# A delta-rule attention layer on one core: the block diagonal of the k by k probabilities as a step of its own, a third stack of keys, and k by k work placed earlier

## The edit

The k by k probabilities on the block diagonal become a step of their own, `kdiag`, one PSUM slot per batch; `blocks` now waits for that step, and `kprobs` makes the blocks beside the diagonal alone, in four groups. There is a third stack of keys (and a fourth buffer of values and of row factors). Queries are loaded in a separate step, `qload`. The order of steps is written anew: projections, k by k scores and `kdiag` of later batches stand one or two batches earlier, and `den` and `blocks` of the next batch follow `inverse` directly.

```diff
+KP = 4
+NK = 3
...
+def later_blocks(g):
+
+    return {0: (0,), 1: (1, 6), 2: (2, 5), 3: (3, 4)}[g]
...

-    o += [("requant", 0), ("gate", 2, 0)] + keys_then_queries(0) + [("vproj", 0), ("requant", 1), ("gate", 2, 1)]
-    o += keys_then_queries(1) + [("vproj", 1), ("requant", 2), ("requant", 3)]
-    o += groups("kscores", 1, 0) + [("kmax", 1, 0)] + groups("scores", 1, 0)[:4] + groups("kprobs", 1, 0)
-    o += [("den", 0), ("blocks", 0)]
-    o += groups("scores", 1, 0)[4:] + [("minus", 1, 0), ("max", 1, 0)] + groups("kscores", 1, 1) + [("kmax", 1, 1), ("gate", 2, 2)]
-    o += groups("probs", 1, 0) + groups("kprobs", 1, 1)
-
-    behind = [[("proj", 1, 2, 1), ("split", 1, 2, 1)], [("proj", 1, 2, 0), ("split", 1, 2, 0)], [("vproj", 2)]]
+    o += [("requant", 0), ("gate", 2, 0)] + keys_then_queries(0) + [("qload", 0), ("vproj", 0), ("requant", 1), ("gate", 2, 1)]
+    o += keys_then_queries(1) + [("qload", 1), ("vproj", 1), ("requant", 2), ("requant", 3), ("gate", 2, 2)]
+    o += groups("kscores", 1, 0) + [("kmax", 1, 0)] + groups("scores", 1, 0)[:4] + [("kdiag", 0), ("den", 0), ("blocks", 0)]
+    o += groups("kprobs", 1, 0) + groups("scores", 1, 0)[4:] + [("minus", 1, 0), ("max", 1, 0)]
+    o += groups("kscores", 1, 1) + [("kmax", 1, 1)] + keys_then_queries(2)
+    o += groups("probs", 1, 0) + [("qload", 2), ("kdiag", 1)] + groups("kprobs", 1, 1) + [("vproj", 2)]
+
+    def one_each(steps):
+        return [[step] for step in steps]
+
+    def queries(b):
+        return one_each(groups("scores", 1, b)) + [[("minus", 1, b), ("max", 1, b)]]
+
+    def out(b):
+        return [[("oT", 1, b)], [("wo", 1, b), ("gate", 3, b)]]
+
+    p1, p2, p3 = (one_each(groups("probs", 1, b)) for b in range(1, B))
+    ahead = [queries(1) + one_each(groups("kscores", 1, 2)) + [[("kmax", 1, 2)], [("gate", 2, 3)], [("proj", 1, 3, 1), ("split", 1, 3, 1)],
+                                                             [("proj", 1, 3, 0), ("split", 1, 3, 0)], [("vproj", 3)], [("kdiag", 2)]],
+             [[("otr", 1, 0)]] + p1[:3] + [[("oT", 1, 0)]] + p1[3:6] + out(0)[1:] + p1[6:] + [[("qload", 3)]]
+             + one_each(groups("kscores", 1, 3)) + [[("kmax", 1, 3)]] + queries(2)[:4] + [[("kdiag", 3)]] + queries(2)[4:],
+             [[("otr", 1, 1)]] + p2[:3] + [[("oT", 1, 1)]] + p2[3:6] + out(1)[1:] + p2[6:] + queries(3),
+             [[("otr", 1, 2)]] + p3[:3] + [[("oT", 1, 2)]] + p3[3:6] + out(2)[1:] + p3[6:]]
     for b in range(B):

-        solve = [[("inverse", b), ("solve", b, 0, 0), ("solve", b, 0, 1)]]
+        solve = [[("inverse", b)] + ([("den", b + 1), ("blocks", b + 1)] if b + 1 < B else []) + [("solve", b, 0, 0), ("solve", b, 0, 1)]]
         for s in range(1, NS):
             solve += [[(kind, b, s - (kind == "update"), half) for half in range(2)] for kind in ("update", "solve")]
-        ahead = behind
-        later = [[g] for g in groups("scores", 1, b + 1)] if b + 1 < B else []
-        if later:
-            later[-1] += [("minus", 1, b + 1), ("max", 1, b + 1)]
...
-                later.insert(2 * i + 2, [g])
-            later.append([("kmax", 1, b + 2)])
-        ahead += later
-        if b + 1 < B:
...
-            behind += [[g] for g in groups("probs", 1, b + 1)[6:]]
-    o += sum(behind, [])
...
     for step in order:
-        chain = step[0] in ("inverse", "update", "solve")
+        chain = step[0] in ("inverse", "update", "solve", "den", "blocks")
         if step[0] == "inverse":
             solving = True
         if solving and not chain:
             if step[0:2] == ("gate", 2):
                 o.append(step)
+                continue
+            if step[0] == "minus" or step[0] == "kscores" and step[3] == KG - 1:
+                o += held + [step]
+                held = []
                 continue
             if ring_of(step) and any(ring_of(h) for h in held):
                 o += held
...
-        if chain and step[-1] == 1 or not solving:
+        if step[0] in ("update", "solve") and step[-1] == 1 or not solving:
...
         nbias = take(NS * Q4)
+        stack["k", 2] = take(H * T // 2).bitcast(BF16).rearrange("p (h t) -> p h t", h=H)
...
-                            wait_pe(sp, ("probs", 0, b + 2, NG - 1))
...
+                            wait_pe(sp, ("probs", 0, b + 2, NGS[0] - 1) if b < 2 else ("probs", 1, max(0, b - NK), NGS[1] - 1)
+                                    if b >= NK else ("fc2", 1, CT - 1))
+                        load_stack("k", layer, b, 0, RUNS_K)
+                        if layer:
+                            if b == 1:
...
+                            elif b >= 2:
+                                wait_pe(sp, ("kprobs", 1, b - 2, KP - 1))
+                            load_stack("kq", layer, b, 0, RUNS_Q)
...
+                elif kind == "qload":
+                    b = step[1]
+                    sp.wait_ge(parts_stored[0], 16 * (B + b + 1))
+                    wait_pe(sp, ("probs", 0, b + 2, NGS[0] - 1) if b < 2 else ("probs", 1, b - 2, NGS[1] - 1))
+                    load_stack("q", 1, b, 1, RUNS_Q)
...
+                elif kind == "kdiag":
+
+                    b = step[1]
+                    pe.wait_ge(mrows["kq", b % 2], row_count("kq", 1, b))
...
+                    slot = acquire(step)
+                    q_, k_ = stack["kq", b % 2], stack["k", stack_of("k", 1, b)]
+                    mask = maskb[:, KQ_STRICT, :]
+                    for a in range(2):
+                        for m in range(BLK // 2):
+                            s, q = divmod(a * BLK // 2 + m, Q4)
+                            for hh in range(HQ):
+                                h = hh * Q4 + q
+                                cols_ = slice(s * BLK, (s + 1) * BLK)
+                                mm(pair(slot)[hh * BLK:(hh + 1) * BLK, a, m * BLK:(m + 1) * BLK], k_[0:MROWS, h, cols_],
+                                   q_[0:MROWS, h, cols_], m == 0, False)
+                        for hh in range(HQ):
+                            rows = slice(hh * BLK, (hh + 1) * BLK)
+                            last = mm(pair(slot)[rows, a, :].rearrange("p (m i) -> p m i", i=BLK), identb[:, rows],
+                                      mask[:, rows].unsqueeze(1).to_broadcast([P, BLK // 2, BLK]), False, True)
+                    wrote(step, last)
+                elif kind == "kprobs":
+
+                    _, layer, b, g = step
+                    slot = acquire(step)
+                    q_, k_ = stack["kq", b % 2], stack["k", stack_of("k", layer, b)]
+                    for s in later_blocks(g):
+                        cols_ = later_cols(slot, g, s)
+                        for q in range(Q4):
+                            for hh in range(HQ):
+                                h = hh * Q4 + q
+                                last = mm(cols_[hh * BLK:(hh + 1) * BLK, q // QP, q % QP, :],
+                                          k_[0:MROWS, h, s * BLK:(s + 1) * BLK], q_[0:MROWS, h, (s + 1) * BLK:T])
...
-                    if b == 0 and s == 0:
-                        pe.wait_ge(pad_ready, 1)
+                    if s == 0:
+                        wait_done(pe, ("kprobs", 1, b, KP - 1), "act")
...
-                        wait_done(pe, ("kprobs", 1, b, KG - 1), "act")
...
                     give_back(step, A(prob[:, hs, T:T + P], lo, ACT.Exp, scale=scale))
+                elif kind == "kdiag":
+                    b = step[1]
+                    slot = filled(step)
+                    if b:
+                        act.wait_ge(blocks_ready, b)
+                    else:
+                        act.wait_ge(gate_ready, NUMBER["weigh", 3, B - 1] + 1)
+                    give_back(step, A(diag, pair(slot).rearrange("p a n -> p (a n)"), ACT.Exp))
                 elif kind == "kprobs":
                     _, layer, b, g = step
                     slot = filled(step)
-                    for at, s in enumerate(group_blocks(g, False)):
-                        n = T - s * BLK
-                        src = block_cols(slot, g, NS - 1 - s, n)
-                        dst = diag[:, s * Q4 * BLK:(s + 1) * Q4 * BLK].rearrange("p (a q i) -> p a q i", a=2, q=QP)
-                        ins = A(dst, src[:, :, :, 0:BLK], ACT.Exp)
-                        if s < NS - 1:
-                            step_(ins)
-                            ins = A(later[b % 2][s].rearrange("p (a q) i -> p a q i", a=2), src[:, :, :, BLK:n], ACT.Exp)
-                        if at == len(group_blocks(g, False)) - 1:
+                    if g == 0 and b >= 2:
+                        act.wait_ge(acc_written, upd_count(b - 2, NS - 2, 1))
+                    for s in later_blocks(g):
+                        ins = A(later[b % 2][s].rearrange("p (a q) i -> p a q i", a=2), later_cols(slot, g, s), ACT.Exp)
+                        if s == later_blocks(g)[-1]:
                             give_back(step, ins)
...
                     b = step[1]
                     if b:
```

(110 more changed lines are left out.)

45 lines of the change are left out of this document (14 added, 31 removed).

## What the kernel has to compute

```python
def _L1_attn_ref(hidden_states, Wq, Wk, Wv, Wb, bb, Wo):    # H = 16 heads, D = 16
    ...
    q, k = _rope(q, k)
    s = jnp.einsum('bihd,bjhd->bhij', k, k) * scale
    s = jnp.where(strict, s, -jnp.inf)                      # strictly lower triangle
    m = jnp.max(s, axis=-1, keepdims=True)
    e = jnp.exp(s - jnp.where(jnp.isfinite(m), m, 0.0))
    ...
    p = e / jnp.where(denom == 0, 1.0, denom)
    L = p * beta.transpose(0, 2, 1)[..., None]
    A = L + jnp.eye(T, dtype=L.dtype)[None, None]
    u = jax.scipy.linalg.solve_triangular(A, v.transpose(0, 2, 1, 3), lower=True)
    sc = jnp.einsum('bihd,bjhd->bhij', q, k) * scale
    sc = jnp.where(causal, sc, -jnp.inf)
    attn = jax.nn.softmax(sc, axis=-1)
    o = jnp.einsum('bhij,bhjd->bihd', attn, u).reshape(B, T, HID)
    return o @ Wo
x = x + _L0_attn_ref(...); x = x + _L0_ffn_ref(...)
x = x + _L1_attn_ref(_L1_cond_ref(...), ...); x = x + _L1_ffn_ref(...)   # 8 experts, 2 per token
```

## Baseline

| | |
|---|---|
| median of three runs | 920.1 us (918.1 to 920.86) |
| profiled execution, its own time | 915.89 us |
| its span | 914.1 us |
| busy: TensorE / VectorE / ScalarE / GpSimd | 529.1 / 569.4 / 281.9 / 231.0 us |
| mean granted TensorE clock | 0.725 of full speed |

### Its profile

The page is one execution under the profiler, slowest core; times in us unless marked ns, Lnnn a source line. Parts: engine busy times, 40 slices in busy tenths (PEclk is TensorE's granted clock), DMA queues, the critical chain, the costliest instruction groups (busy, mean ns, idle before and its releaser), DMA issues. The chain is left out here.

```text
span 914.1 us, 17666 instructions
## 1 busy us (share of the span) xinstructions
PE 529.1 (58%) x7348; PEld 408.9 (45%) x7348; DVE 569.4 (62%) x1036; ACT 281.9 (31%) x710; POOL 231.0 (25%) x321
## 2 busy tenths in 40 slices
PE   0344741634656597446456536844786673399981
PEld 0233531523443243334344424633564563399981
DVE  6679489488895687675617652745264417377753
ACT  3331242133332451025640232323320304055520
POOL 2000000000000000200866812850285005324435
PEclk9766875676656799666567557965786955599996
DMA  8442050050001000461003400060000124466414
GB/s 319 130 96 36 1 104 0 1 104 0 1 1 47 1 0 0 99 142 41 3 4 70 79 7 4 20 128 8 6 10 6 12 110 174 165 220 216 142 39 135
DMA packets 52065, 61.28 MB, mean 67 GB/s; under 512 B 25408, under 2 KB 45392, under 8 KB 47504
## 3 DMA queue, kind: packets, MB, share of 16 engines
q1 hardware_dynamic: 50176, 55.15, 22.6%
q0 software_dynamic: 1808, 4.99, 1.8%
HBM read 45.24 MB, written 13.63 MB: 64 GB/s over the span
## 5 line engine op out<-in xcount | busy, mean ns | idle before, releaser
L749 PE MATMUL psum<-arena 128*32 128x32 bf16 (+20 forms) x5512 | 370.3, 281 | 283.3 <-DVE arena L1370 72.4
L749 PEld LDWEIGHTS psum<-arena 128*32 128x32 bf16 (+8 forms) x5512 | 269.0, 130 | 385.9 <-issue 84.9
L1804 POOL TENSOR_TENSOR arena<-arena 128x31 f32<-128x31 f32 (+15 forms) x124 | 69.3, 559 | 9.7
L1190 ACT ACTIVATE psum<-psum,arena 128x256 f32<-128x256 f32 (+7 forms) x128 | 45.7, 364 | 78.5 <-DVE arena L1431 78.5
L1802 POOL TENSOR_TENSOR arena<-arena 128x31 f32<-128x31 f32 (+15 forms) x124 | 64.6, 521 | 9.7
L1153 ACT ACTIVATE arena<-psum 128x512 f32<-128x512 f32 (+1 forms) x48 | 35.4, 737 | 62.5 <-PE psum L749 62.3
L1355 DVE RECIPROCAL arena<-arena 128x512 f32<-128x512 f32 x16 | 53.7, 3353 | 0.5
L1441 DVE TENSOR_REDUCE arena<-psum 128x2 f32<-128x512 f32 (+1 forms) x48 | 41.4, 862 | 19.5 <-PE psum L749 19.0
L1094 ACT ACTIVATE arena<-arena 128x255 f32<-128x255 f32 x64 | 27.1, 495 | 73.0 <-DVE arena L1333 73.0
L1347 DVE TENSOR_TENSOR_SCAN arena<-arena 128x255 f32<-128x255 f32 x64 | 42.6, 727 | 3.6 <-ACT arena L1094 3.4
L1815 POOL TENSOR_TENSOR fc_second_parts<-arena,fc_first_parts 128x2048 fp32r<-128x2048 f32 x6 | 27.9, 4652 | 63.5 <-ACT fc_first_parts L1258 63.5
(11 more groups left out here) (176 smaller groups left out, 955.9 us busy)
## 6 DMA issues: line engine op xcount, KB each, us to landing
arena<-fc SPq DMA_DIRECT2D x16, 1024.0 KB, 5.2
arena<-parts SPq DMA_DIRECT2D x40, 256.0 KB, 4.6
parts<-arena SPq DMA_DIRECT2D x16, 384.0 KB, 3.2
arena<-parts SPq DMA_DIRECT2D x40, 128.0 KB, 5.3
dispatched<-arena SPq DMA_DIRECT2D x1, 2048.0 KB, 16.9
arena<-arena SPq DMA_DIRECT2D x128, 8.0 KB
arena<-dispatched SPq DMA_DIRECT2D x8, 256.0 KB, 3.9
expert_rows<-arena SPq DMA_DIRECT2D x8, 256.0 KB, 2.2
```

What stands on the lines that cost most here:

```text
L749: return nc.tensor.matmul(out, lhsT, rhs, start=start, stop=stop)
L1190: ins = A(s_, s_, ACT.Exp, bias=nbias[:, n:n + 1], accum_out=ncc[b % 3][:, n:n + 1])
L1804: ins = G_.tensor_tensor(X3[:, k + 1:BLK, 0:w], X3[:, k + 1:BLK, 0:w], tmp, ALU.add)
```

## On the chip

Faster: a run takes 3.6% less time than it did.

| | before | changed |
|---|---|---|
| median | 919.1 us (907.82 to 920.86, 4 runs) | 882.66 us (877.89 to 889.51, 4 runs) |
| ratio, 95% interval | | 0.9639 [0.9588, 0.969] |
| span of the profiled execution | 914.1 us | 887.7 us |

The changed kernel is faster by 3.6%, 33 us by the ratio. The profiled execution of the changed kernel was the longest of its four, so the traces show 26.4 us of this.

A forecast was written before the change was run, and what follows sets the result against it. The prediction took GpSimd's inversions to pace the kernel before, and TensorE, VectorE and their round trips after. Gains of 50 us and 7 us: 920.1 - 57 = 863 us, 8 times in 10 between 840 and 888 us.

The forecast's parts named there:

- the kernel is paced by GpSimd around the change: Four diagonal-block inversions of about 42 us each set the pace; GpSimd's idle gaps between them, 95.2 us, lie on the chain.
- at most 79 us can go: Between inversions an estimated 5.5 us must remain, 16.5 us for three gaps, so at most 79 us of idle time go.
- TensorE, VectorE and their round trips become the pace: Between GpSimd's second and fourth start, these replace GpSimd as pace: 60 us per batch instead of 85, gaining 50 us.
- 97 us of TensorE's work: TensorE's work between GpSimd's second and fourth start, 170 us apart, at 57% busy; GpSimd's floor there is 95 us.
- the first gap gives 7 us more: GpSimd's idle time between its first two inversions, 12.29 us before the change, shrinks and gains 7 us more.
- The rival, five score groups in a row on a ring of two slots: Score groups ahead of the solve steps keep each batch's loop long, no gap closes: 928 us; chance of slower 0.05.
- The direction and the range: Whole kernel: faster with chance 0.92; time between 840 and 888 us, 8 times in 10.

## Afterwards

### Why the kernel became faster, and why by less than forecast

Here the hand-over is VectorE's transposition of a batch's diagonal towards GpSimd, the take-back is its transposition of the finished inverse, and a loop is the work between two take-backs: loops 0 and 1 end with the second and the third, the last loop with the fourth.

The main cause is the earlier hand-over of the diagonal to GpSimd: it waits for one short step instead of for all k by k probabilities, and follows the previous take-back directly. In a kernel with the old order of work that otherwise had the change, a ratio of 0.9676 to the kernel before became 0.9968 when only this hand-over was put back, 26 us by the medians (886.07 to 912.24). In the traces 16.3 us of this lie where GpSimd's start decides: the first hand-over came 5.4 us later, and the last loop grew by 10.9 us. Another 7.2 us lie in loops 0 and 1, at whose ends VectorE waited for no inversion, so no wait for GpSimd explains them.

The third stack adds about 6 us: with only the last keys' load waiting again, 891.87 us instead of 886.07, and a wait of TensorE of 7.4 us came back. The intervals of these two just overlap. For the new order of the fill work no gain is shown: with the old order put back the ratio was 0.9676 [0.9638, 0.9713], against 0.9639 [0.9588, 0.969] with the new one. A second measurement of the changed kernel gave 0.965 by the median of four executions and 0.957 by its two shortest, so up to 10 us stay possible.

Point by point:

- That the kernel is paced by GpSimd around the change, with its idle gaps on the chain: right for two stretches of four. Before the change VectorE waited for an inversion at the first batch (18.28 us) and the last (8.40 us). There the time is the hand-over's delay plus some 44 us: the last loop lasted 63.0 us with the hand-over 19.1 us behind the take-back, and 47.2 us with 3.0 us. In the two loops between, VectorE took the results 15 and 26 us after they were ready. With 23 of 31 elimination steps left out, the kernel before gained 21 us (0.979), though GpSimd worked 104 us less. Part of that gain need not be waiting: VectorE's work up to the last take-back shrank as well, from 138.1 to 130.7 us. The Trainium skill ("PSUM — Partial Sum Buffer", section "Engine vs sequencer instructions") says that the queues of ScalarE, VectorE and GpSimd are strictly first in, first out. The changed kernel's trace agrees: a result ready at 594.40 us was taken at 621.53 by a VectorE that had been working through its list.
- That at most 79 us can go: this held, but it is a loose bound, taken from gaps of which the middle ones were slack.
- That TensorE, VectorE and their round trips become the pace, at 60 us per batch instead of 85, for a gain of 50 us: the mechanism held, the size did not. In the changed kernel VectorE waited for GpSimd only 1.20 us, and leaving out 23 of 31 elimination steps there gained 7 us by the ratios. Between the second and the fourth start of GpSimd lie 136.4 us (490.24 to 626.61), 68 per batch, a gain of 33.5 us. The forecast put 97 us of TensorE's work into 120 us, 81%; in the trace TensorE was busy for 88.1 of 136.4 us, 65%, after 56% before the change.
- That the first gap gives 7 us more: this step failed, with the wrong sign. The gap grew from 12.29 to 16.80 us, and the time between the first two starts from 54.3 to 60.0 us. The projections and values of batch 2 now stand ahead of the first solve. From the first hand-over to the first take-back VectorE's work rose from 18.0 to 28.2 us, TensorE's from 21.4 to 31.7, and VectorE then stood 17.75 us for batch 2's values before it came to the inverse, 12 us after GpSimd had it. That stretch went from 44.1 to 57.1 us. The forecast booked what moving work forward takes out of the loops and not what it puts in where it lands. By the traces the new order took 17.3 us out of the loops and put 17.3 us around them.
- Not booked: GpSimd's first start came 2.5 us earlier (430.24 instead of 432.79), as VectorE waited 1.7 us instead of 5.6 for the diagonal. From GpSimd's fourth start to the end the changed kernel took 3.9 us more (261.1 instead of 257.2).
- The rival, five score groups in a row on a ring of two slots that keep the loops long, did not come: TensorE's waits for ScalarE's exponentials in loops 0 and 1 fell from 16.3 and 13.1 us to 8.9 and 5.8, and these loops became 8.3 and 16.4 us shorter.

The direction and the range held, with the time near the range's upper end. Of the 57 us forecast, 33 came by the ratio.

What stays open: the two halves of the hand-over's change, the shorter wait and the earlier place, were not taken apart in the old order of work. In the changed kernel, putting back only the wait for all probabilities cost 15 us by the ratios (0.9639 to 0.9798), while the traces differ by 7.5. Which operation inside loops 0 and 1 would have to shrink next was not tried.

### What to carry to other kernels

To judge what a shorter run of a producer would give, read its consumer's wait for the result and not the producer's gaps: here 21 us came, with waits of 26.7 us and gaps of 95.2. It is an estimate and not a bound, as the changed kernel gained 7 us with a wait of 1.20 us. What an earlier start can give is another question: with the early hand-over in the old order of work the trace became 27.7 us shorter, though VectorE's waits for GpSimd only fell from 26.7 to 20.5 us. When work is moved ahead of a dependent chain, book it where it lands; here, in lists that run in order, 17.3 us taken out of the loops came back around them. Where a producer is the pace, as in the last loop here, hand over its input sooner and directly behind its last result: 19.1 us of delay became 3.0.

### What the runs showed of the hardware

VectorE was slower while GpSimd had more to do. With 23 of 31 elimination steps left out of the changed kernel, the 84 VectorE operations of the solve's updates (128x16, operands in on-chip memory) took 242 ns in the mean instead of 289, and 247 instead of 285 in the kernel before. Reductions of 128x512 out of PSUM did not change: 683 and 682 ns, and 685 and 681 ns.

The same instructions ahead of the change did not take the same time in each trace. In the kernel before and in the one with short inversions, the code up to the first hand-over is the same, but from 200 to 300 us TensorE's mean granted clock was 0.62 in one and 0.72 in the other, both between its two levels of 1.2 and 2.4 GHz. Its 381 matmuls there took 57.54 and 48.99 us, and the first hand-over came at 430.77 and 424.77 us. So places in these two traces differ by 6 us that the inversions don't explain, and their stretches are better compared from the first hand-over on. Of the nine traces of this case seven have 0.62 to 0.65 there, and the two with short inversions 0.72 and 0.74; whether this goes with the execution or with the kernel isn't shown. The two rows, of the kernel before and of the one with short inversions:

```profile
200.00:300.00 100.00, 57.54 (x381) 40.21 (x381) 80.85 (x110) 32.20 (x55) 3.74 (x5) 0.62 0.07 16
```

```profile
200.00:300.00 100.00, 48.99 (x381) 36.71 (x381) 85.42 (x117) 37.19 (x67) 3.74 (x5) 0.72 0.05 13
```
